# An attention block and a quantised feed-forward block in one kernel: early loads held back, GpSimd's work cut and moved, first-layer tiles rounded in pairs

### Which function is being tuned?

```python
def reference(x, ctx, Wc, bc, W1, b1, W2, b2, s1, s2):      # x 16x128x256, ctx 16x128x64
    # attention: 16 heads of 16, in 4 groups that share keys and values; q is the normalised x
    q, k, v = layernorm(x), ctx, ctx
    probs = softmax(einsum('bghsd,bgtd->bghst', q, k) / sqrt(16))
    x = x + einsum('bghst,bgtd->bghsd', probs, v) @ Wc.T + bc
    # feed-forward 256 -> 1024 -> 256, 4-bit fake quantisation
    y  = quant(layernorm(x), s1, -8, 7)
    w1 = quant(W1, max|W1| / 7, -8, 7);  w2 = quant(W2, max|W2| / 7, -8, 7)
    b1 = quant(b1, s1 * max|W1| / 7, int32); b2 = quant(b2, s2 * max|W2| / 7, int32)
    h  = quant(relu(y @ w1.T + b1), s2, 0, 15)
    return x + h @ w2.T + b2          # quant(x, s, lo, hi) = clip(round(x / s), lo, hi) * s
```

### What does the change do?

The x, keys, values and second-layer weights that are needed later, and the broadcast of bc, are no longer issued with the first loads but after the row maxima of given periods; of the four copies of block 0's maxima two go to ScalarE's DMA queue. The addition of bc moves from one block in each period to four blocks in each of periods 1 to 4, into X1. The second norm's scaling and shifting goes from GpSimd to ScalarE (`norm2`), with scale and shift made by GpSimd (`rstd2`), and the scaling by 1/s1 is folded into the variance. Biases of both layers go through their steps together (nine instead of fourteen), the correction of the second layer takes five steps instead of six, and both are done earlier, as are the scaling and rounding of the weights. VectorE rounds two first-layer tiles with one instruction, and four tiles (`ASIDE`) use a PSUM bank that is free then in place of P_H. Some places in the lists of VectorE and TensorE change.

```diff
...
-        HID.update({8: ([], [0, 1]), 9: ([2], [3, 4]), 10: ([5], [6, 7]), 12: ([], [8]),
-                    13: ([9], [10]), 14: ([11], [12]), 15: ([13], [14, 15])})
+        HID.update({8: ([], [0, 1]), 9: ([2, 3], [4]), 10: ([5, 6], [7]), 12: ([], [8]),
+                    13: ([9], [10]), 14: ([11], [12]), 15: ([13, 14], [15])})
+        ASIDE = {1: P_AT, 3: P_QT, 6: P_QT, 14: P_QT}
...
-        SEARCH = {1: [(0, 0), (0, 1)], 2: [(0, 2), (0, 3), (1, 0)], 3: [(1, 1), (1, 2), (1, 3)]}
-        SCALE = {5: [(0, 0), (0, 1)], 6: [(0, 2), (0, 3)], 7: [(1, 0)], 8: [(1, 1)], 9: [(1, 2), (1, 3)]}
+        SEARCH = {1: [(0, 0), (0, 1), (0, 2)], 2: [(0, 3), (1, 0), (1, 1)], 3: [(1, 2), (1, 3)]}
+        SCALE = {5: [(0, 0), (0, 1), (0, 2)], 6: [(0, 3), (1, 0), (1, 1)], 7: [(1, 2), (1, 3)]}
         IDLES = {0: (0, 2), 1: (0, 3), 2: (2, 2), 3: (2, 1), 4: (2, 0)}
-        SUMS = {p: (2 * p + 4, 2 * p + 6) for p in range(6)}
+        BIAS = {6: range(0, 4), 7: range(4, 9)}
+        ADDS = {1: range(0, 4), 2: range(4, 8), 3: range(8, 12), 4: range(12, 16)}
+        SUMS = {0: (4, 6), 1: (6, 8), 2: (8, 10), 3: (10, 12), 4: (12, 14), 9: (14, 16)}
+        SQUARES = {1: (4, 6), 2: (6, 8), 3: (8, 10), 4: (10, 12), 7: (12, 14), 10: (14, 16)}
...
-            t = P_H if i <= 2 * NF or i % 2 == 0 else P_QT
+            if i <= 2 * NF:
+                t = ASIDE.get(i, P_H)
+            else:
+                t = P_H if i % 2 == 0 else P_QT
...
                 if p == 0:
+                    sp.dma_start(BC[:, :], bc.rearrange("(a n) -> a n", a=1).to_broadcast([S, D])).then_inc(bc_in, 16)
+                    load_x(4)
+                if p == 1:
+                    load_k(2)
                     load_x(5)
+                if p == 2:
+                    load_v(1)
+                if p == 3:
                     load_k(3)
-                    load_v(1)
-                if p == 1:
+                if p == 5:
                     load_v(2)
...
             load_x(2)
             load_k(1)
             load_x(3)
-            sp.dma_start(BC[:, :], bc.rearrange("(a n) -> a n", a=1).to_broadcast([S, D])).then_inc(bc_in, 16)
             load_v(0)
-            load_x(4)
-            load_k(2)
             def maxima(b):
                 r = b % RING
                 sp.wait_ge(nmt_done, b + 1)
-                for q in range(4):
+                for q in range(2 if b == 0 else 4):
                     sp.dma_start(QT[HD::32, r, :, 32 * q:32 * q + 32], NMT[32 * q:32 * q + G * HG, b % 2, :]).then_inc(nm_row[r], 16)
...
             def rstd2(b):
                 pool.wait_ge(mv2_done, b + 1)
-                pool.tensor_scalar(VE2[:, b:b + 1], MV2[:, b, 1:2], EPS, 1.0, ALU.add, ALU.mult).then_inc(ve2_done, 1)
+                if b == 0:
+                    pool.wait_ge(square_ready, 1)
+                pool.tensor_scalar(VE2[:, b:b + 1], MV2[:, b, 1:2], EPS, SC[:, S1SQ:S1SQ + 1], ALU.add, ALU.mult).then_inc(ve2_done, 1)
+                pool.tensor_scalar(NM2[:, b:b + 1], MV2[:, b, 0:1], -1.0, 0.0, ALU.mult, ALU.add).then_inc(nm2_done, 1)
                 pool.wait_ge(ve2_done, b + 1)
-                pool.tensor_tensor(RS2[:, b:b + 1], VE2[:, b:b + 1], HALF[:, 0:1], ALU.pow).then_inc(rs2_done, 1)
-                pool.tensor_scalar(NM2[:, b:b + 1], MV2[:, b, 0:1], -1.0, 0.0, ALU.mult, ALU.add).then_inc(nm2_done, 1)
-                if b == 0:
-                    pool.wait_ge(scales, 1)
-                pool.wait_ge(rs2_done, b + 1)
-                pool.tensor_tensor(RQ2[:, b:b + 1], RS2[:, b:b + 1], SC[:, RSA:RSA + 1], ALU.mult).then_inc(rq2_done, 1)
+                pool.tensor_tensor(RQ2[:, b:b + 1], VE2[:, b:b + 1], HALF[:, 0:1], ALU.pow).then_inc(rq2_done, 1)
+                pool.wait_ge(nm2_done, b + 1)
+                pool.wait_ge(rq2_done, b + 1)
+                pool.tensor_tensor(NMQ2[:, b:b + 1], NM2[:, b:b + 1], RQ2[:, b:b + 1], ALU.mult).then_inc(nmq2_done, 1)
...
-            def norm2(b):
-                pool.wait_ge(rq2_done, b + 1)
-                pool.wait_ge(nm2_done, b + 1)
-                pool.tensor_scalar(YA[:, b % 2, :], X1[:, b, :], NM2[:, b:b + 1], RQ2[:, b:b + 1],
-                                   ALU.add, ALU.mult).then_inc(ya_done, 1)
...
             for p in range(NB + 4):
-                if p - 2 in SUMS:
-                    root1(*SUMS[p - 2], p + 1)
+                if p - 1 in SQUARES:
+                    root1(*SQUARES[p - 1], SQUARES[p - 1][0] // 2 + 1)
                 if p - 1 in SUMS:
                     mean1(*SUMS[p - 1])
+                if there(p - 4):
+                    rstd2(p - 4)
                 if 3 <= p + 2 < NB:
                     norm1(p + 2)
                 if there(p - 4):
-                    rstd2(p - 4)
-                    norm2(p - 4)
                     round2(p - 4)
-                if p == 1:
-                    pool.wait_ge(bc_in, 16)
-                if there(p - 1):
-                    pool.wait_ge(q_done, p)
-                    pool.tensor_tensor(X[:, p - 1, :], X[:, p - 1, :], BC[:, :], ALU.add).then_inc(xb_done, 1)
+                for b in ADDS.get(p, ()):
+                    if b == 0:
+                        pool.wait_ge(bc_in, 16)
+                    for c, (first, _) in enumerate(CX):
+                        if first == b:
+                            pool.wait_ge(x_in[c], 16)
+                    pool.tensor_tensor(X1[:, b, :], X[:, b, :], BC[:, :], ALU.add).then_inc(xb_done, 1)
                 for w, c in SCALE.get(p, ()):
                     w_int(w, c)
-                if p == 6:
-                    biases(0, range(7))
-                if p in (7, 8, 9):
-                    biases(1, (2 * (p - 7), 2 * (p - 7) + 1))
+                biases(BIAS.get(p, ()))
                 if p == 10:
                     correction()
...
-                vec.tensor_tensor(X1[:, b, :], P_PJ[:, D:2 * D], X[:, b, :], ALU.add).then_inc(x1_done, 1)
+                vec.tensor_tensor(X1[:, b, :], P_PJ[:, D:2 * D], X1[:, b, :], ALU.add).then_inc(x1_done, 1)
...
-            def quantise(i):
-                n, f = divmod(i, NF)
-                place, at = half(n)
-                dve.wait_ge(relu_done, i + 1)
-                wait(dve, res_done, FIRST[min(n, 3) - 1] if n >= 2 else 0)
-                vec.tensor_scalar(HM[:, place, f, at], HF[:, i % 4, 0:size(n) * S], UMAX, HMAGIC, ALU.min, ALU.add).then_inc(hm_done, 1)
+            def quantise(i, n=2):
+                k, f = divmod(i, NF)
+                place, at = half(k)
+                dve.wait_ge(relu_done, i + n)
+                wait(dve, res_done, FIRST[min(k, 3) - 1] if k >= 2 else 0)
+                vec.tensor_scalar(HM[:, place, f:f + n, at], HF[:, i % 4:i % 4 + n, 0:size(k) * S], UMAX, HMAGIC,
+                                  ALU.min, ALU.add).then_inc(hm_done, n)
...
-            late = []
+            FIRST_PAIR = {9: 0, 11: 6}
+            LAST_PAIR = {9: 2, 10: 4, 13: 8, 14: 10, 15: 12}
             for p in range(NB):
-                for i in late:
-                    quantise(i)
+                if p in FIRST_PAIR:
+                    quantise(FIRST_PAIR[p])
                 row_max(p, 0)
                 if p == 5:
                     scales_of_weights()
                 if there(p - 3):
                     divide(p - 3)
+                if p == 4:
+                    max_over_rows()
                 row_max(p, 1)
                 turn_max(p)
-                if p == 4:
-                    max_over_rows()
+                for k in UNITS[p]:
+                    result(k)
                 if there(p - 3):
                     add_x(p - 3)
                     aggr2(p - 3)
-                for i in HID[p][0]:
-                    quantise(i)
-                for k in UNITS[p]:
-                    result(k)
+                if p in LAST_PAIR:
+                    quantise(LAST_PAIR[p])
                 for w, c in SEARCH.get(p, ()):
                     abs_max(w, c)
                 if p == 3:
                     dve.wait_ge(sa_in, 32)
+                    vec.tensor_tensor(SC[:, S1SQ:S1SQ + 1], SA[:, 0:1], SA[:, 0:1], ALU.mult).then_inc(square_ready, 1)
                     vec.reciprocal(SC[:, RSA:RSA + 2], SA[:, :]).then_inc(scales, 1)
-                if p == 10:
+                if p == 9:
                     total()
-                late = HID[p][1]
...
+            def norm2(b):
+                act.wait_ge(nmq2_done, b + 1)
+                wait(act, yb_done, b - 1)
+                sc.activation(YA[:, b % 2, :], X1[:, b, :], ACT.Identity, bias=NMQ2[:, b:b + 1],
+                              scale=RQ2[:, b:b + 1]).then_inc(ya_done, 1)
...
+            def first_maxima():
+                act.wait_ge(nmt_done, 1)
+                for q in range(2, 4):
+                    act.dma_start(QT[HD::32, 0, :, 32 * q:32 * q + 32], NMT[32 * q:32 * q + G * HG, 0, :]).then_inc(nm_row[0], 16)
...
+                if there(p - 4):
+                    norm2(p - 4)
...
```

(149 more changed lines are left out.)

### What does the profiler show before the change?

One profiled execution on the slowest core, in us unless ns is written; L12 is line 12 of the kernel. 1 busy time (PEld: TensorE's weight loads), 2 busy tenths in 40 slices (PEclk: granted clock), 3 DMA queues, 4 the chain that ended last, 5 costly groups with the idle time before them and its releaser, 6 DMA issues.

```text
span 156.8 us, 3525 instructions
## 1 busy us (share of the span) xinstructions
PE 129.6 (83%) x1188; PEld 80.6 (51%) x1188; DVE 118.6 (76%) x250; ACT 89.5 (57%) x151; POOL 86.1 (55%) x210
## 2 busy tenths in 40 slices
PE   7995498977868893797889789998877999889992
PEld 2573173735545572444355747575632435458760
DVE  4589119999799996679797877989997467965752
ACT  3135148638396871968565336666654856357770
POOL 3454505185828988898984888627264433652000
PEclk9999569999999999999999999999999999999998
DMA  4999960000000000000000010101010000102211
GB/s 112 263 360 411 361 209 2 0 6 7 2 0 6 2 1 2 1 6 1 6 0 2 0 44 0 40 1 35 1 41 2 2 33 0 38 33 69 100 67 67
DMA packets 7927, 9.14 MB, mean 58 GB/s; under 512 B 3171, under 2 KB 5862, under 8 KB 7910
## 3 DMA queue, kind: packets, MB, share of 16 engines
q1 hardware_dynamic: 5600, 6.56, 12.8%
q10 hardware_dynamic: 2310, 2.37, 4.4%
HBM read 6.69 MB, written 2.10 MB: 56 GB/s over the span
## 4 chain that ended last, share of the span: by engine, by line
PE 48%; DVE 20%; ACT 9%; POOL 8%; issue 7%; DMA 3%; SPq 1%; DVEq 0%; POOLq 0%; ACTq 0%
DVE NMAX L481 8%; PE P_S L743 8%; PE P_PJ L802 6%; PE P_S L738 6%; PE P_H L830 6%; PE P_AT L840 4%; PE P_S L840 4%; ACT HF L645 4%; DMA QT<-NMT 3%; PE P_AT L789 3%; PE P_PJ L874 3%; DVE AMX L451 2%; PE P_QT L733 2%; PE P_QT L830 2%; DVE HM L522 2%
## 5 line engine op out<-in xcount | busy, mean ns | idle before, releaser
L481 DVE TENSOR_REDUCE NMAX<-P_S 128x8 f32<-128x1024 f32 x32 | 38.4, 1206 | 10.9 <-PE P_S L738 10.7
L610 ACT ACTIVATE PR<-P_S 128x1024 f32<-128x1024 f32 x32 | 32.7, 1022 | 24.2 <-PE P_S L743 24.2
L743 PE MATMUL P_S<-QT,KT 32*128 32x512 f32 x128 | 38.0, 668 | 7.9 <-DVE NMAX L481 3.9
L738 PE MATMUL P_S<-KT,QT 32*128 32x128 f32 x512 | 36.8, 287 | 0.5 <-ACT QT L615 0.5
L738 PEld LDWEIGHTS P_S<-KT,QT 32*128 32x128 f32 x512 | 31.3, 190 | 2.0 <-ACT QT L615 2.0
L645 ACT ACTIVATE HF<-P_H,B,SC 128x512 f32<-128x512 f32 (+1 forms) x28 | 20.0, 716 | 18.6 <-PE P_H L830 18.4
L522 DVE TENSOR_SCALAR HM<-HF 128x512 f32<-128x512 f32 (+1 forms) x40 | 16.5, 418 | 9.8 <-ACT HF L645 9.3
L743 PEld LDWEIGHTS P_S<-QT,KT 32*128 32x128 f32 x128 | 10.3, 191 | 21.6 <-issue 17.2
L802 PE MATMUL P_PJ<-WCT,ONT 128*128 128x256 f32 x64 | 17.3, 392 | 3.5 <-DVE ONT L514 3.4
L830 PE MATMUL P_H<-YT,W1T 128*128 128x512 bf16 (+1 forms) x56 | 15.0, 350 | 5.5 <-ACT HF L645 4.4
L789 PE MATMUL P_AT<-PR,V 128*32 128x512 f32 x128 | 17.1, 604 | 1.6 <-DVE X L526 1.5
(11 more groups left out here) (110 smaller groups left out, 212.7 us busy)
## 6 DMA issues: line engine op xcount, KB each, us to landing
out_x<-X SPq DMA_DIRECT2D x16, 128.0 KB, 1.8
X<-in_x SPq DMA_DIRECT2D x3, 512.0 KB, 6.9
W1R<-in_w1t ACTq DMA_DIRECT2D x2, 512.0 KB, 7.9
W2R<-in_w2t ACTq DMA_DIRECT2D x2, 512.0 KB, 7.7
QT<-NMT SPq DMA_DIRECT2D x64, 2.0 KB
V<-in_v SPq DMA_DIRECT2D x2, 256.0 KB, 7.1
KT<-in_kt SPq DMA_DIRECT2D x1, 512.0 KB, 7.8
V<-in_v SPq DMA_DIRECT2D x1, 512.0 KB, 6.5
```

The source lines that it names most:

```text
L481: vec.tensor_reduce(NMAX[:, b % 2, 2 * HG * j:2 * HG * (j + 1)].rearrange("p (g h) -> p g h", h=HG), P_S[:, 2 * j:2 * j + 2, :].rearrange( ...
L610: sc.activation(PR[:, b % 2, 2 * j:2 * j + 2, :], P_S[:, 2 * j:2 * j + 2, :], ACT.Exp).then_inc(pr_done, 1)
L738: return mm(P_S[:, g, hh * S:(hh + 1) * S], QT[rows, b % RING, hh, :], KT[rows, b, :], start=True, stop=True, tile_position=(32 * g, 0))
L743: return mm(P_S[:, g, :], KT[rows, b, :], QT[rows, b % RING, :, :].rearrange("p h s -> p (h s)"), start=True, stop=True, tile_position=(32 ...
```

### How long did it take before?

| what | value |
|---|---|
| median of 3 runs | 159.73 us (158.37 to 159.94) |
| the profiled execution | 159.38 us, span 156.8 us |
| busy share of the span | TensorE 83%, VectorE 76%, ScalarE 57%, GpSimd 55% |
| TensorE busy, by stretch | 16 to 24 us: 6.27 of 8; 60 to 70: 6.88 of 10; 90 to 110: 18.87 of 20 |
| VectorE busy, by stretch | 16 to 24 us: 1.17 of 8; 24 to 40: 14.94 of 16; 50 to 60: 9.24 of 10 |
| GpSimd busy, by stretch | 16 to 24 us: 1.83 of 8; 50 to 80: 26.52 of 30 |
| granted TensorE clock | 16 to 24 us: 0.58 of full speed; elsewhere 0.97 to 1.00 |

### What happened to the run time?

Change in run time: -1.1%.

The kernel after takes 157.44 us in the median (156.72 to 158.18) and the kernel before 159.76 us (157.83 to 161.34), 12 runs of each: a ratio of 0.989, 95% interval 0.986 to 0.993. The forecast was 150.7 us, so 6.7 us of the expected gain are missing, and the time lies above the stated range, which ended at 155.5 us. The profiled execution took 157.38 us, with a span of 155.5 us.

A forecast was written before the change was run, and what follows sets the result against it. Different bounds by period: TensorE waiting on loads at the start, VectorE in periods 4 to 7, ScalarE's weight scaling delaying tiles in 8 and 9, TensorE from 11. 159.7 - 4.5 - 2 - 2.5 - 0.5 + 0.5 = 150.7 us, between 147.0 and 155.5.

The forecast's parts named there:

- the joint price of this scaling and of the 16 earlier additions of the bias: All periods: ScalarE's new scaling and the 16 earlier additions cost back about 0.5 us.
- The rival: Periods 5 to 7: GpSimd's backlog limits; scaling back on GpSimd would give 157 to 159.5 us; no chance stated.
- The paced loads: Start: block 0's row maxima land at about 13.7 us, gaining 4 us, plus 0.5 us from one weight search in idle time.
- The wait of the first turn for GpSimd's rounding: Periods 4 to 7: GpSimd loses a 0.55 us scaling and 0.72 us addition per period; the 2.44 us wait nearly vanishes, 2 us.
- Spare banks and earlier weight scaling: Periods 8 and 9: TensorE waits 4.4 us for first-layer tiles' ReLU; about 2.5 us returned.
- Later gains: From period 11, TensorE busy nearly all the time: pairs of roundings save VectorE a little off the path, 0.5 us.
- the way to the other side: Postponed loads late (4.5 us), ScalarE stalls on GpSimd's statistics (6.6 us): 161.8 us; slower by over 1% given 0.04.

### Why was the prediction wrong?

The main cause: moving the second norm's scaling from GpSimd to ScalarE costs 11.7 us in this kernel. With only that scaling put back on GpSimd, the changed kernel took 145.73 us in place of 157.44 (timed beside a kernel before of 160.13 and of 159.76 us); put alone into the kernel before, the move made it 6 us slower (166.14 against 160.13 us). The prediction gave 0.5 us as the joint price of this scaling and of the 16 earlier additions of the bias, and that is the term that failed: it was sized by the work that ScalarE gets, and not by the waiting.

The forecast missed by less than this term did, by luck. Its gains added up to 9.5 us (4.5 + 2 + 2.5 + 0.5), and without the move the change gave 14.4 us (160.13 to 145.73). So the gains were forecast too small by about 5 us and the cost by about 11.

How it costs so much can be followed in the timeline of the changed kernel. The statistics of block 3 were ready at 48.6 us (an instruction of 0.18 us at 48.39). GpSimd had three weight roundings and four bias steps ahead of them in its list, took them up at 52.62 us, and had scale and shift done at 54.0. In ScalarE's list the scaling stood in front of the period's second exponential, so ScalarE idled 3.66 us and that exponential ran at 54.53 us; with the scaling back on GpSimd it ran at 51.34. The copy of the queries followed late, and TensorE idled 1.79 us for it. ScalarE's weight scaling, which comes behind both, was late too, and GpSimd waited 2.19 us for that before it could round the weights. The statistics of block 4 were ready at 54.2 us and stood behind that wait, two weight roundings, five bias steps and a root of the first norm; GpSimd took them up at 62.92 us (at 60.13 with the scaling on GpSimd, where ScalarE does not wait for them), and ScalarE idled 5.00 us. This time the scaling stood in front of the copy of the turned block as well, whose PSUM bank TensorE needs for the next queries: TensorE idled 4.62 us, VectorE 5.93 us. So GpSimd and ScalarE waited for each other in turn. The granted TensorE clock was 0.66 of full speed on average between 57.0 and 72.2 us, and 1.00 in the same stretch of the run with the scaling on GpSimd. It fell to half at 58 us, after TensorE had been busy for 0.94 us of the stretch from 54.4 to 57.0, and the work at the lower clock took longer (four transposes of queries 1.09 us in place of 0.66). How much of the 11.7 us is the clock's was not separated.

The Trainium skill, "PSUM — Partial Sum Buffer", section "Engine vs sequencer instructions", states that "ScalarE/VectorE/GpSimdE queues are strict FIFO". The trace agrees: the copy of the turned block was possible when its turn ended at 59.2 us (58.21 + 1.03) and ran at 64.82, behind the waiting scaling.

That the place in the list matters, and not the work alone, was shown by moving the scaling on ScalarE behind the copy of the turned block, the second exponential and the copy of the queries: 152.18 us, 5.3 us less than the change as it was made. The rest of the difference to the kernel with the scaling on GpSimd, 6.4 us, is only read from traces: at the later place ScalarE still waits 1.95 us for GpSimd ahead of the first ReLU, which comes 3.9 us later than with the scaling on GpSimd, and 1.4 us are lost behind period 15, where the last four scalings were not moved back. How much of the 6.4 us is ScalarE's 9.6 us of added work was not separated.

The rival, that GpSimd's own list is the limit, since weight roundings and bias steps were packed into periods 5 to 7, falls: with the scaling back GpSimd was busy for 85.0 us in place of 79.1, and the kernel was faster. GpSimd's lateness is a condition of the stall; it hurt because ScalarE was made to wait for it.

The other steps of the prediction:

- The paced loads were expected to land the first copied maxima at about 13.7 us and to give 4.5 us. The first exponent matmul came at 15.07 us (17.70 before), so 2.6 us and not 4 were gained at that place, and the lead reached 4.0 us by period 7. The loads alone in the kernel before gave 4.6 us, interval 3.1 to 5.4 us by the ratio. The size was right; the landing at 13.7 us, from which it was worked out, was not.
- The wait of the first turn for GpSimd's rounding, 2.44 us, was expected to go, for 2 us. The wait went, but in the change as made its gain was lost with the new wait. With the scaling on GpSimd TensorE had no idle time before the turn either, and period 8 (from its first row maximum on VectorE to that of period 9) took 7.0 us (61.45 - 54.47), against 11.7 us with the loads alone (66.19 - 54.46). So the rest of the change is worth 4.7 us in this period; how much of that is the vanished wait and how much the spare banks and the earlier weight scaling was not separated.
- Spare banks and earlier weight scaling were expected to give 2.5 us in the next periods. From period 9 to 12 the changed kernel gained 3.2 us on the kernel before (3.4 us with the scaling on GpSimd), and TensorE's wait for the ReLUs in the bank P_H, 4.4 us before, is gone. Right, slightly undersized; which of the two parts gave it was not tested.
- Later gains were expected at 0.5 us. From period 12 to the end the changed kernel gained 1.9 us, and 3.2 us with the scaling on GpSimd: too small.

The prediction named the stall of ScalarE on GpSimd's numbers, as the way to the other side, and gave it 0.55 us, the length of one scaling, in each of 12 periods. The mechanism was right and the reasoning for its size was not. ScalarE waited 18.5 us for these numbers in all, in 13 waits of very different price. The two of 3.66 and 5.00 us, in periods 7 and 8, stood in front of work that TensorE needed, and 2.8 and 8.2 us were lost in these two periods against the run with the scaling on GpSimd; with the other eleven, 9.8 us in all and at most 1.9 us each, only 0.2 us more were lost up to period 15 and 1.3 us behind it. A sign of the lateness was in the trace of before: TensorE waited 2.44 us for GpSimd at the turn already, and GpSimd's busy share between 50 and 80 us was 88% (26.52 of 30).

### What carries over to other kernels?

Before an instruction is moved to an engine with idle time, look at what its inputs wait for: an engine that works through its list in order passes a late producer's delay on to everything behind the wait. An engine's idle share is no room for such an instruction if the work behind it is what others wait for; here a chain that GpSimd did alone became one that crosses to ScalarE and back in every period. If it must move, put it behind the urgent work of that engine, and size the cost from the producer's lateness in the trace and from what stands behind the wait, not from the instruction's length.

### What did the runs show of the hardware that was not expected?

The scaling of a 128x256 tile took as long on ScalarE (599 ns in the mean) as on GpSimd (579 ns with the scaling back there, 601 ns in the kernel before), so the move shortened nothing. A rounding of two 128x512 tiles with one VectorE instruction took 684 ns, against 492 ns in the mean for one tile before.
